# A fused transformer kernel on one core: the routing of the last expert layer as a fourth stage of the batch pipeline, and later weight loads

## The diff under test

The part of the back stage behind v1 becomes a stage of its own, `last`, which runs one block later: an iteration now holds the front of batch b+3, the mid of b+2, the back of b+1 and the last of b. Normalisation 3, the scaled rows and the statistics get buffers of their own (h3, xn2, stats2, mv2, vare2, rstd2, den2), with one more copy of h per batch on GpSimd. The loop has 13 iterations instead of 14; one more block stands ahead of it and one more behind it. Each kind of block around the loop has its own weights for `in_turn`, and the loop has new ones. The weights, biases and bin pads that the front stage doesn't need are loaded in the first front block instead of in the setup. In the passes VectorE reads each expert number from its table once instead of twice; three tables move into a free part of xb, and the scratch for dynamic DMAs is set to 8192 bytes. Local variables named `last` are renamed `final` or `added`.

```diff
-def work(front, mid, back, lead=False):
+def work(front, mid, back, last, lead=False):
...
+    if last:
+        step("take", POOL, 0.8, "take", 3)
     if back:
...
-        step(stream, DVE, 1.75, "stats", i, after=after + {1: [(DVE, "xn", 0)], 3: [(DVE, "xn", 1)]}.get(i, []))
+        step(stream, DVE, 1.75, "stats", i, after=after + ([(DVE, "xn", 0)] if i == 1 else []))
         step(stream, POOL, 1.3, "pow", i, after=[(DVE, "stats", i)])
-        step(stream, DVE, 1.65, "xn", i, after=[(POOL, "pow", i)] + ([(DVE, "mom"), (DVE, "xnT", 0)] if i == 1 else [(PE, "v1")] if i == 2 else [(DVE, "xnT", 1)] if i == 3 else []))
+        step(stream, DVE, 1.65, "xn", i, after=[(POOL, "pow", i)] + ([(DVE, "mom"), (DVE, "xnT", 0)] if i == 1 else [(PE, "v1")] if i == 2 else []))
         step(stream, PE, 0.55, "turn_x", i, after=[(DVE, "xn", i)], takes=[(("xnT", i), 2)])
         step(stream, DVE, 0.68, "xnT", i, after=[(PE, "turn_x", i)], ends=[("xnT", i)])
...
-                step(b, DVE, 0.9, "turn", G, after=[(PE, "turn", G)], ends=[("turned", G)])
+                step(b, DVE, 0.9, "turn", G, after=[(PE, "turn", G)] + ([(DVE, "lgT", 1)] if G == 0 else []), ends=[("turned", G)])
         step(b, PE, 5.5, "v1", after=[(DVE, "turn", GROUPS - 1)], takes=[("v1", 2)])
         step(b, DVE, 2.0, "v1", after=[(PE, "v1"), (POOL, "take", 2)], ends=["v1"])
         step("out", SP, 0.3, "out", after=[(DVE, "v1")], lag=3)
-        norm(b, 3, [(DVE, "v1")])
-        route(b, 1)
-        step(b, DVE, 0.4, "OH", after=[(DVE, "route", 1)])
-        step(b, DVE, 0.8, "xs", after=[(DVE, "route", 1)])
-        step(b, PE, 0.4, "rank", after=[(DVE, "OH")], takes=[("rank", 1)])
-        step(b, DVE, 2.2, "places", after=[(PE, "rank")], ends=["rank"])
-        step(b, POOL, 6.8, "scatter", after=[(DVE, "places"), (DVE, "xs")], lag=3)
+
+    if last:
+        d = "last"
+        norm(d, 3, [(POOL, "take", 3)])
+        route(d, 1)
+        step(d, DVE, 0.4, "OH", after=[(DVE, "route", 1)])
+        step(d, DVE, 0.8, "xs", after=[(DVE, "route", 1)])
+        step(d, PE, 0.4, "rank", after=[(DVE, "OH")], takes=[("rank", 1)])
+        step(d, DVE, 2.2, "places", after=[(PE, "rank")], ends=["rank"])
+        step(d, POOL, 6.8, "scatter", after=[(DVE, "places"), (DVE, "xs")], lag=3)
     return out
 
 
 
-PRIORITY = {("front", "act"): 225, ("back", "pe"): 125, "st": 250, "weigh": -275, "tanh": 75, "same shape": -50, "k": -275,
-            "y": -275, "quad": -200, ("route", "pe"): -200, "form": -100, ("front", "dve"): -275, "stats": -150,
-            ("back", "act"): -175, "square": -300, "turn": 225, "eval": 300, "gate": 275}
+
+STEADY = {("front", "act"): -125, "k": 225, "y": -300, "quad": -225, ("back", "act"): -300, "eval": 125, "tok": -250,
+            ("next", "pe"): -175, "form": -250, ("values", "pe"): -300, "q": 75, "v1": -150, ("back", "dve"): 150, "sums": -200}
+FILL = {"shift": -300, "xn": -225, "sums": 125, "simT": 300, "route": -200, "h1": -275, "stats": -250, "turn_x": 50,
+        "cwT": -200, ("front", "dve"): -175, ("route", "dve"): 100, "check": 275, "st": 275, "weigh": -200,
+        ("front", "pe"): 25, "score": 150, "v": 175, "h1T": 250, ("values", "pe"): -250, "pick": 200}
+BEGUN = {"k": -200, "y": -275, "quad": -200, ("back", "act"): -250, ("next", "pe"): -300, "form": -275, ("values", "pe"): -225,
+         "sums": -150, "same shape": -75, "moments": -225, "cwT": -250, "oT": -50, "check": 200, "turn_lg": -250, "turn": 200,
+         ("mid", "dve"): -50, "ksum": -200, "square": -225, "v": -200, "h1": -225, "shift": 100, ("mid", "act"): -200}
+DRAIN = {"turn_lg": -100, "same shape": -275, "st": 300, ("route", "act"): 275, ("back", "pe"): -250, ("mid", "act"): 275,
+         ("back", "dve"): -225, "quad": 300, "weigh": -125, ("mid", "pe"): -175, ("back", "act"): 150, ("last", "pe"): -225,
+         "up": -125, "gate": 25}
+PRIORITY = {(True, True, False, False): FILL, (True, True, True, False): BEGUN, (False, True, True, True): DRAIN}
...
-def in_turn(steps):
+def in_turn(steps, priority):
...
-                         key=lambda c: way[c[1][3]] + PRIORITY.get(c[1][:2], 0) + PRIORITY.get(c[1][3][1], 0)
-                         + (c[1][1] == "pe" and SHAPE.get(c[1][3][1], "whole") == shape[0]) * PRIORITY.get("same shape", 0))
+                         key=lambda c: way[c[1][3]] + priority.get(c[1][:2], 0) + priority.get(c[1][3][1], 0)
+                         + (c[1][1] == "pe" and SHAPE.get(c[1][3][1], "whole") == shape[0]) * priority.get("same shape", 0))
...
-        h = [sb(f"h{i}", [TW, NT, D]) for i in range(3)]
-        xn = [sb(f"xn{i}", [TW, NT, D + 1]) for i in range(2)]
+        h = [sb(f"h{i}", [TW, NT, D]) for i in range(4)]
+        xn = [sb(f"xn{i}", [TW, NT, D + 1]) for i in range(2)] + [sb("xn2", [TW, NT, D])]
         xnT = [sb(f"xnT{i}", [D, T]) for i in range(2)]
-        stats = [sb(f"stats{i}", [TW, NT, 6]) for i in range(2)]
-        mv = [sb(f"mv{i}", [TW, NT, 2]) for i in range(2)]
-        vare = [sb(f"vare{i}", [TW, NT]) for i in range(2)]
-        rstd = [sb(f"rstd{i}", [TW, NT]) for i in range(2)]
+        stats = [sb(f"stats{i}", [TW, NT, 6]) for i in range(3)]
+        mv = [sb(f"mv{i}", [TW, NT, 2]) for i in range(3)]
+        vare = [sb(f"vare{i}", [TW, NT]) for i in range(3)]
+        rstd = [sb(f"rstd{i}", [TW, NT]) for i in range(3)]
...
-        den = [sb(f"den{i}", [TW, NT]) for i in range(2)]
+        den = [sb(f"den{i}", [TW, NT]) for i in range(3)]
...
-        e_tab = sb("e_tab", [1, PP], I32)
-        t_tab = sb("t_tab", [1, PP], I32)
-        at_tab = sb("at_tab", [1, PP], I32)
+        e_tab, t_tab, at_tab = [tables[0:1, SORTED + PP * i:SORTED + PP * i + PP].bitcast(I32) for i in (8, 9, 10)]
...
+        later_loads = [
+            (wout[:], w_out.rearrange("(c p) d -> p c d", p=128)),
+            (wxx[:, 0:U], Wx), (wxx[:, U:2 * U], Wx), (wt[:], Wt),
+            (bt2[0:U, :], bt.rearrange("(u o) -> u o", o=1)), (bt2[U:2 * U, :], bt.rearrange("(u o) -> u o", o=1)),
+            (ba_s[:], ba.rearrange("(o p) -> o p", o=1).broadcast_to([128, 1])),
+            (wr[0][:], Wr), (br_s[32:32 + E, :], br.rearrange("(e o) -> e o", o=1)),
+            (wr[1][:], Wg), (br_s[64:64 + E, :], bg.rearrange("(e o) -> e o", o=1)),
+            (w1[:], W1.rearrange("e d f -> d e f")),
+            (b1_s[:].rearrange("p e c -> p (e c)"), b1.rearrange("e (c p) -> p (e c)", p=128)),
+            (b2_s[:], b2), (c1T[:].rearrange("p e c -> p (e c)"), c1.rearrange("e (c p) -> p (e c)", p=128)),
+        ]
+        later_loads += [(w2[:, e], W2[e].rearrange("(c p) d -> p c d", p=128)) for e in range(E)]
+        later_loads += [(x_bins[e * BIN:e * BIN + ROWS, :], ones[:]) for e in range(E)]
...
-                    (wqkv[:], w_qkv), (wout[:], w_out.rearrange("(c p) d -> p c d", p=128)),
-                    (wxx[:, 0:U], Wx), (wxx[:, U:2 * U], Wx), (wt[:], Wt),
-                    (bt2[0:U, :], bt.rearrange("(u o) -> u o", o=1)), (bt2[U:2 * U, :], bt.rearrange("(u o) -> u o", o=1)),
-                    (wa2[0:U, :], Wa), (wa2[U:2 * U, :], Wa),
-                    (ba_s[:], ba.rearrange("(o p) -> o p", o=1).broadcast_to([128, 1])),
-                    (wr[0][:], Wr), (br_s[32:32 + E, :], br.rearrange("(e o) -> e o", o=1)),
-                    (wr[1][:], Wg), (br_s[64:64 + E, :], bg.rearrange("(e o) -> e o", o=1)),
-                    (w1[:], W1.rearrange("e d f -> d e f")),
-                    (b1_s[:].rearrange("p e c -> p (e c)"), b1.rearrange("e (c p) -> p (e c)", p=128)),
-                    (b2_s[:], b2), (c1T[:].rearrange("p e c -> p (e c)"), c1.rearrange("e (c p) -> p (e c)", p=128)),
+                    (wa2[0:U, :], Wa), (wa2[U:2 * U, :], Wa), (wqkv[:], w_qkv),
                 ]
-                loads += [(w2[:, e], W2[e].rearrange("(c p) d -> p c d", p=128)) for e in range(E)]
...
-                sp.wait_ge(ones_made, 1)
-                for e in range(E):
-                    sp.dma_start(x_bins[e * BIN:e * BIN + ROWS, :], ones[:]).then_inc(loaded, 16)
-                N_LOADS[0] = 16 * (len(loads) + K + E)
+                N_LOADS[0] = 16 * (len(loads) + K)
                 sp.wait_ge(loaded, N_LOADS[0])
...
-        def batch(front, mid, back, bx, by, x_next, lead=False):
-
-            order, bank, nth, had, _ = in_turn(work(front, mid, back, lead))
-            TAKES = (1 if back else 0) + (1 if mid else 0)
+        def batch(front, mid, back, last, bx, by, bz, x_next, lead=False):
+
+            order, bank, nth, had, _ = in_turn(work(front, mid, back, last, lead), PRIORITY.get((front, mid, back, last), STEADY))
+            TAKES = int(last) + int(back) + int(mid)
+            TAKEN = {3: 1, 2: int(last) + 1, 1: TAKES}
...
+                        if not mid:
+                            for dst, src in later_loads:
+                                sp.dma_start(dst, src, allow_slow_non_contiguous=True).then_inc(later_loaded, 16)
...
+                        if not mid:
```

(125 more changed lines are left out.)

123 lines of the change are left out of this document (61 added, 62 removed).

## The program it belongs to

```python
h = tok(x, vc_dict, W1, b1, W2, b2)              # 4x4 patches, stride 3 -> 441 tokens of 128
h = concatenate([h, txt], axis=1)                # + 77 text tokens: 518 rows per image
h = h + attn(layernorm(h), w_qkv, w_out)         # 8 heads of 64, exact 1.5-entmax over 518 keys
h = h + moe(layernorm(h), Wr, br, W1, b1, W2, b2)   # 8 experts 128-512-128, top 2 by softmax gate
h = h + additive(layernorm(h), Wx, Wt, bt, Wa, ba)  # below
h = h + switch(layernorm(h), Wg, bg, V1, c1, V2, c2) # below
return h

# additive attention
k = x @ Wx; q = x @ Wt                           # U = 64
e = exp(einsum('bijq,qo->bij', tanh(q[:, :, None, :] + k[:, None, :, :] + bt), Wa) + ba[0])
v = einsum('bij,bjd->bid', e / (sum(e, -1) + 1e-7), x)

# last expert layer: one expert per token, output in the order of the experts
probs = softmax(xf @ Wg + bg); pmax = max(probs, -1); routes = argmax(probs, -1)
xs = xf * pmax[:, None]
for e in range(8):
    y = relu(xs @ V1[e] + c1[e]) @ V2[e] + c2[e]
    out_tok = where((routes == e)[:, None], y, out_tok)
order = argsort(routes)
return out_tok[order]
```

## The kernel as it stood

| | us |
|---|---|
| median of 3 executions | 5495.57 (5492.47 to 5503.35) |
| profiled execution | 5492.1 |
| its span | 5490.3 |
| TensorE matmul busy | 4832.1 (88%) |
| VectorE busy | 3394.1 (62%) |
| ScalarE busy | 3803.9 (69%) |
| GpSimd busy | 1373.7 (25%) |
| mean granted TensorE clock | 0.936 |

### Profiler output for the unedited kernel

One profiled execution on the slowest core, in us unless ns is written; L12 is line 12 of the kernel. 1 busy time (PEld: TensorE's weight loads), 2 busy tenths in 40 slices (PEclk: granted clock), 3 DMA queues, 4 the chain that ended last, 5 costly groups with the idle time before them and its releaser, 6 DMA issues. The chain is left out here.

```text
span 5490.3 us, 110414 instructions
## 1 busy us (share of the span) xinstructions
PE 4832.1 (88%) x41783; PEld 3020.6 (55%) x41783; DVE 3394.1 (62%) x9764; ACT 3803.9 (69%) x6225; POOL 1373.7 (25%) x986
## 2 busy tenths in 40 slices
PE   4678998989898999989898989989898989996657
PEld 2346564655556564646555565646565565654256
DVE  3666576766666675766666676757666666642044
ACT  1322877969596868878686959688696969686912
POOL 2130505041321405050413214050504223030000
PEclk8589999999999999999999999999999999997789
DMA  3000101010000001010100000010100000002011
GB/s 93 23 7 20 42 3 32 17 34 17 30 20 27 23 5 45 3 32 17 34 17 31 20 16 35 4 47 1 34 17 31 20 27 23 12 8 68 1 34 44
DMA packets 74409, 139.20 MB, mean 25 GB/s; under 512 B 16290, under 2 KB 55662, under 8 KB 67566
## 3 DMA queue, kind: packets, MB, share of 16 engines
q1 hardware_dynamic: 70766, 127.30, 7.2%
q0 software_dynamic: 3072, 4.27, 0.3%
HBM read 83.40 MB, written 14.04 MB: 18 GB/s over the span
## 5 line engine op out<-in xcount | busy, mean ns | idle before, releaser
L1300 ACT ACTIVATE arena<-K,Q 128x518 f32<-128x518 f32 x4160 | 2671.0, 718 | 345.0 <-PEq L1735 217.1
L1177 PE MATMUL ps<-arena,wasel 128*32 128x259 f32 x16640 | 1160.9, 400 | 92.4 <-ACT arena L1300 85.1
L1476 DVE BATCH_NORM_STATS2 tally<-arena 104x6 f32<-104x259 f32 x2560 | 904.9, 416 | 292.6 <-ACT arena L1250 290.0
L1250 ACT ACTIVATE arena<-ps,ntau 104x518 f32<-104x518 f32 x1280 | 821.5, 689 | 373.1 <-PE ps L939 327.2
L939 PE MATMUL ps<-arena 64*104 64x259 f32 x5120 | 771.1, 420 | 106.9 <-ACT arena L1250 101.8
L1177 PEld LDWEIGHTS ps<-arena,wasel 128*32 128x32 f32 x16640 | 461.7, 112 | 696.4 <-issue 252.7
L822 POOL TENSOR_TENSOR rstd<-vare,neg_half 104x5 f32<-104x5 f32 x64 | 76.3, 1192 | 2592.3 <-DVE vare L1393 2591.9
L837 POOL TENSOR_SCALAR arena<-arena 104x518 f32<-104x518 f32 x320 | 510.1, 1594 | 614.3 <-DVE arena L1585 612.8
L1585 DVE TENSOR_TENSOR arena<-ps,tau_all 104x518 f32<-104x518 f32 x640 | 416.2, 693 | 397.1 <-PE ps L1079 391.5
L939 PEld LDWEIGHTS ps<-arena 64*104 64x104 f32 x5120 | 431.7, 176 | 411.9 <-issue 246.7
L1153 PE MATMUL ps<-w,arena 128*104 128x128 f32 x5120 | 589.7, 275 | 1.3
(11 more groups left out here) (273 smaller groups left out, 4609.6 us busy)
## 6 DMA issues: line engine op xcount, KB each, us to landing
xb<-in_x SPq DMA_DIRECT2D x17, 2048.0 KB, 8.2
arena<-arena SPq DMA_DIRECT2D x32, 1040.0 KB, 5.9
tau_all<-tau_rows SPq DMA_DIRECT2D x64, 420.9 KB
xb<-x_bins SPq DMA_DIRECT2D x72, 64.0 KB, 1.8
w<-in_L_ffn_W SPq DMA_DIRECT2D x2, 2048.0 KB, 8.5
w<-in_L_ffn_W SPq DMA_DIRECT2D x16, 256.0 KB, 6.9
out<-arena SPq DMA_DIRECT2D x8, 512.0 KB, 3.3
out<-h SPq DMA_DIRECT2D x16, 208.0 KB
```

Of the source, the lines that this page charges most:

```text
L1177: last = mm(ps[LOGITS][32 * g:32 * g + 32, c, 0:HALF], wasel[:, m, :], th[:, n % TH_RING, N * g + HALF * c:N * g + HALF * c + HALF], start ...
L1250: A(halves(R[:, n % RING_R, :]), P(key)[0:TW, :, 0:HALF], ACT.Relu, bias=ntau[:, hd, t:t + 1]).then_inc(READ(key), 1)
L1300: made = A(th[:, n % TH_RING, N * g:N * g + N], K2[:, 0:N], ACT.Tanh, bias=Q2[:, i:i + 1])
L1476: last = V.bn_stats(tally[:, hh, t, c, :], R[:, slot, HALF * c:HALF * c + HALF])
```

## Timing with the edit

Faster: a run takes 3.8% less time than it did.

The changed kernel takes 5291.5 us (median of 4 runs, 5283.58 to 5293.83) against 5497.14 us in the same comparison: a ratio of 0.9623, 95% interval 0.9606 to 0.9639. Its profiled execution has a span of 5290.7 us, 199.6 us less than before.

The account below looks back on a forecast made before the run. TensorE was taken to set the pace, busy 283 of roughly 304 us per iteration. Seam 140, setup 16 and passes 20 sum to 176 us, so about 5320 us; 10 us for poorer packing gives 5330 us, range 5265 to 5415 us.

Parts of the forecast that it names:

- the seam: Between loop iterations: 8 us less idle time and 2 us less slow clock each, 140 us over 14 blocks.
- the 8 us of idle time: At the seam: v1 (5.8 us) fits TensorE's 7 us wait and routing moves on, saving 8 us idle per iteration.
- the restart behind the barrier: At the iteration's start: restart and barrier stay as they were, with no gain counted.
- the slow clock: TensorE at the seam, mean granted clock 0.64: 2 us of slow clock saved per iteration.
- such a loss: Whole kernel: orders that pack less well on the chip, 10 us added to the forecast time.
- The third copy on GpSimd: Iteration head: three h copies and routing delay squares and tokens 6 us in 13 iterations; about 5540 us; slower 0.04.
- The block of front and mid: Block ahead of the full blocks: the prediction gave no term or size for it.
- The drain: After the loop: gains about 8 us; the added eighth block costs about 8 us beyond what the block before sheds.
- The register load in the passes: Expert passes, chain through VectorE: one register load less, 0.28 us each, gives 20 us in 72 passes.
- The setup: Before the first block: ends at 39.1 us behind DMA loads, GpSimd ready at 22.0; later large loads give 16 us.

## Afterwards

### Why the total fell in its range, and four of its terms were off

The prediction was 5330 us with a range from 5265 to 5415 us; measured were 5291.5 us. The direction, and the seam between two iterations as a place of gain, were right. That the total lies in the range is luck as well: the seam gave 70 us less than its term, while the blocks around the loop and the passes gave 89 us more than theirs.

**The main cause.** The largest single part of the 199.6 us between the two profiles is the full blocks, those that hold every stage: 14 of 298.8 us instead of 303.8, 70 us. Before, TensorE waited 7.1 us in each for normalisation 2 with nothing left to do. v1, the matmuls that sum up the additive attention of another batch, had to run early, for 29 us of normalisation 3, routing and scatter hung behind it in the same block (it ended at 1114.4 us, the last scatter was issued until 1143.2 us). With the routing in the next iteration, the order puts v1 between the last expert's sum and the transposes of normalisation 2, and the wait is 1.0 us. With v1 forced back ahead of the last expert's sum and all else kept, except that the order moved the front's V matmuls out of this stretch too, the wait was 5.4 us again, full blocks took 307.6 us and the kernel 5418.6 us. Stage and order belong together. The fourth stage with the old weights left v1 early, with a wait of 5.4 us, and its full blocks took 307.7 us (5479.6 us in all). The new weights with three stages put v1 late while the routing still hung behind it, and full blocks took 341.4 us (5965.3 us). With four stages, but the last one made to wait for v1 of the same block, it was 341.3 us again.

**The seam, forecast at 10 us in each of 14 blocks, 140 us together.** It came to 5.0 us each. The waits of the seam fell from 12.9 to 3.3 us in the iteration shown, more than the 8 us of idle time assumed, and the mean granted clock in the 20 us around it rose from 0.64 to 0.80. But of these 9.6 us only 6.1 are the wait that v1 was to fill. The other 3.5 us came from the restart behind the barrier, which the prediction said would stay: TensorE's first matmul came 5.8 us after its last one before and 2.3 us after it now. What failed most was to take the seam's gain as the block's. Elsewhere the same order packs less well: waits behind GpSimd's squares grew from 1.2 to 3.8 us, and a wait of 3.1 us appeared ahead of the token matmuls. Over the 14 blocks, TensorE's busy time fell from 283.5 to 282.6 us per block, 0.9 us where 2 us had been put down for the slow clock, and its idle time from 20.3 to 16.2 us. So with 9.6 us gone at the seam some 5.5 us came up elsewhere. The prediction knew of such a loss and put it at 10 us for the whole kernel.

**The third copy on GpSimd, the strongest way to a loss.** The prediction feared that three copies of h at the head of an iteration, with the routing, would hold back squares and tokens by 6 us. The copies do take 6.9 us for three at the head of the iteration shown, where one in the last block, with VectorE waiting for it, takes 0.71 us. The 6.3 us that the prediction read for two was not the usual case: in the kernel before two took 3.8 us in 11 of 14 full blocks. The Trainium skill, "SBUF — State Buffer", section "SBUF: two separate sides", says that a GpSimd instruction and a VectorE instruction with two SBUF inputs block each other for a whole instruction. The trace agrees: the copies run beside VectorE's products of two SBUF tensors (2.9 us each). But the copy is not on TensorE's path: without the third one the wait behind the squares was 3.8 us as with it, full blocks took 297.9 us, 0.9 us less, which is about the difference between two profiles of the same loop (298.8 and 299.5 us), and the kernel 5283.0 us.

**The block of front and mid, forecast without a gain.** It fell from 301.2 to 266.3 us, 35 us. It holds the same stages before and after, and the order of its steps made the difference: with the old weights in the changed kernel it took 302.8 us, with the new ones in the kernel before 261.1 us. The prediction did not cost the orders around the loop at all.

**The drain, forecast at no net gain (8 us won, 8 us for the added block).** It gained 27 us: 31.3 us in its first block, less 4.0 us in the rest with the added block. Here too the two parts need each other: the stage alone brought that block from 247.1 to 240.2 us, the weights alone to 240.6 us, both to 215.8 us.

**The register load in the passes, forecast at 20 us.** It gave 47 us. Put back alone, it brought the passes from 169.7 to 216.8 us, against 216.9 us before. The price was taken from the chain of waits, 0.28 us from a row of this read to the start of the next one. But that row is the read's register operations. Its load had started 0.3 us earlier, beneath a piece that the chain puts down to a running VectorE instruction, and the prediction left it out:

```profile
L1956 DVEq TENSOR_LOAD <-e_tab x1: 298/298/298, 5402.0 to 5402.0; - x1
L1956 DVEq FUSED_REGOPS  x1: 190/190/190, 5402.3 to 5402.3; - x1
```

The whole read is 0.30 us of load, 0.19 us of register operations and 0.02 us of assertion on the engine's queue, 0.51 us; with the gaps between them it holds the queue for 0.6 us, from 5402.0 to 5402.6 us. All of it delays the instructions behind it, since that queue, not the arithmetic (96 of 217 us), set the pace; 47 us over 72 passes is 0.65 us each. After it TensorE sets the pace, at 158 of 170 us. The Trainium skill, "Runtime: NRT & Kernel Launch", section "Instruction fetch mechanics", puts such a load at about 200 ns per register, and its terms say that these are loads from HBM; by that an estimate would be 14 us. From these tables on the chip the trace shows 304 ns for the load alone, and the measurement decides.

**The setup, forecast at 16 us.** It gave 18.2 us, as read (the two times it was read from, 39.1 and 22.0 us, are 17 us apart): the first matmul moved from 39.1 to 15.3 us, and the box sums on GpSimd, which end near 22 us, then set the start. The front block, which took over the loads, is no longer than before (191.7 against 192.6 us).

**Left open.** What the restart of TensorE behind the barrier hangs on was not found. In the kernel before, its first matmul came 1.9 us after its last one in the loop's first iteration, and 5.3 to 6.0 us after it in all 13 that the loop reached by its jump back, though GpSimd, ScalarE and VectorE started within 0.3 us of each other there:

```profile
544.23 2.06 PE L1079 MATMUL ps<-arena 64*104 64x259 f32 x8 [1.87 <-PEq L1735]
...
853.78 2.06 PE L1079 MATMUL ps<-arena 64*104 64x259 f32 x8 [5.60 <-issue]
```

In the changed kernel it was 2.3 to 2.4 us in the 12 reached by the jump, and so it was with four stages and the old weights and with three stages and newly chosen weights; so it hangs on neither the stage nor the tuned weights alone. Over the 14 full blocks these waits fell from 76 to 33 us. How much of the 70 us is theirs is not shown, but it is probably a small part: in the kernel of three stages with the new weights, where some iterations started some 3 us later than others with the same code, the four late ones took 342.1 us on average and the other nine 341.0 us. Nor is it shown that no order of three stages could gain; the one tried took 305.4 us per full block. The setup's gain was not tried alone.

### What to carry to other kernels

In this kernel the pipeline's seam was won only when a stage boundary and the order of the steps changed together: first free the filler of whatever hangs behind it, then see in the trace that it really stands in the wait, and judge the whole iteration, since a greedy order can give part of it back elsewhere. Price a scalar register load by all of its instructions on the engine's queue, not by its piece of the chain. Parts around the loop that run once can be worth as much as the loop: here the setup, the front-and-mid block, the drain and the passes gave 129 of 200 us.

### What was not expected of the hardware

A register load cost an engine bound by its queue 0.65 us per pass, more than the 0.51 us of its recorded instructions. Two copies of 104 x 640 floats on GpSimd took 3.8 us beside VectorE's products, and one took 0.71 us alone. TensorE alone of the engines restarted over 3 us late behind the barrier in 13 of the 14 iterations of one kernel's loop, and in four of 14 of another's with the same code in each.
